# ScalarE copies the next tile's turned probabilities earlier in its step, and each weight piece is split over two steps

## What was changed

ScalarE's step gets a new order. The first half of the turned probabilities is copied a step ahead in the program (tile t+1 at the end of step t, where it was tile t near the start of step t). Squares, second norm and quantising come behind that copy. The float16 copy of the hidden rows (`h_high`) goes from the second norm's step to the middle of the next step. A piece's two ScalarE operations are parted: the high half in one step, the scaling in place in the next, both ahead of the exponent. The piece's loads and GpSimd's subtraction move one step earlier. No engine's operations change in number or size.

```diff
+        def split_piece(t, lag):
+            n, rest = divmod(t + lag, 2)
+            return n if rest == 0 and 0 <= n < NSPLIT else None
...
-                    if t % 2 == 0 and 2 <= (t + 6) // 2 < NSPLIT:
-                        split_load((t + 6) // 2)
+                    if split_piece(t, 7) is not None and split_piece(t, 7) >= 2:
+                        split_load(split_piece(t, 7))
...
-                    if t % 2 and 0 <= (t + 3) // 2 < NSPLIT:
-                        split_low((t + 3) // 2, t + 5)
+                    if split_piece(t, 4) is not None:
+                        split_low(split_piece(t, 4), t + 5)
...
                     nc.scalar.mul(high, part, up).then_inc(high_done, 1)
-                    nc.scalar.mul(part, part, up).then_inc(up_done, 1)
+
+                def split_up(n):
+                    nc.scalar.mul(raw[n % 2][:, :], raw[n % 2][:, :], splits[n][3]).then_inc(up_done, 1)
...
                 for t in steps:
-                    if pair(t, 2) is not None:
-                        squares(pair(t, 2))
-                    if tile(t):
-                        turned_probs(t, 0)
                     if pair(t, 1) is not None:
                         value_high(pair(t, 1))
...
                     if tile(t + 2):
                         query(t + 2)
+                    if pair(t, 7) is not None:
+                        h_high(pair(t, 7))
+                    if split_piece(t, 5) is not None:
+                        split_high(split_piece(t, 5))
+                    if t == -4:
+                        split_high(0)
+                    if split_piece(t, 4) is not None:
+                        split_up(split_piece(t, 4))
                     if tile(t + 1):
                         exponent(t + 1)
...
                     if tile(t + 3):
                         key_scales(t + 3)
+                    if tile(t + 1):
+                        turned_probs(t + 1, 0)
+                    if pair(t, 2) is not None:
+                        squares(pair(t, 2))
+                    if pair(t, 6) is not None:
+                        second_norm(pair(t, 6))
                     if pair(t, 3) is not None:
                         quantise_out(pair(t, 3))
-                    if t % 2 and 0 <= (t + 3) // 2 < NSPLIT:
-                        split_high((t + 3) // 2)
-                    if pair(t, 6) is not None:
-                        second_norm(pair(t, 6))
-                        h_high(pair(t, 6))
```

## What the kernel has to compute

```python
def bitlinear(x, w, g):
    x_norm = rmsnorm(x, g)
    x_q = x_norm + stop_gradient(activation_quant(x_norm) - x_norm)
    w_q = w + stop_gradient(weight_quant(w) - w)
    return einsum('btc,oc->bto', x_q, w_q)
...
Q, K, V = (split_heads(bitlinear(x, w, g)) for w, g in ((wq, gq), (wk, gk), (wv, gv)))
scores = einsum('bhtd,bhsd->bhts', Q, K) / math.sqrt(D_K)
attn = softmax(scores, axis=-1)
out = einsum('bhts,bhsd->bhtd', attn, V)
return bitlinear(out.transpose(0, 2, 1, 3).reshape(B, T, C), wo, go)
...
x = x + self_attention(layernorm(x), ...)
x = x + cross_attention(layernorm(x), ctx_1024, ...)
x = x + experts(layernorm(x), ...)
```

## Baseline

| | before |
|---|---|
| time, median of 3 runs | 849.64 us (849.62 to 853.33) |
| the profiled execution: its own time, its span | 846.46 us, 844.7 us |
| TensorE busy | 721.7 us, 85% of the span |
| VectorE busy | 566.7 us, 67% |
| ScalarE busy | 454.4 us, 54% |
| GpSimd busy | 388.7 us, 46% |
| stretch 110 to 130 us: TensorE, VectorE, ScalarE busy | 17.51, 16.55, 14.49 us of 20 |
| granted TensorE clock, 110 to 130 us | 0.91 |
| granted TensorE clock, 190 to 210 us | 0.66 |

### Its profile

The page is one execution under the profiler, slowest core; times in us unless marked ns, Lnnn a source line. Parts: engine busy times, 40 slices in busy tenths (PEclk is TensorE's granted clock), DMA queues, the critical chain, the costliest instruction groups (busy, mean ns, idle before and its releaser), DMA issues. The chain is left out here.

```text
span 844.7 us, 26921 instructions
## 1 busy us (share of the span) xinstructions
PE 721.7 (85%) x10796; PEld 524.5 (62%) x10796; DVE 566.7 (67%) x1049; ACT 454.4 (54%) x875; POOL 388.7 (46%) x468
## 2 busy tenths in 40 slices
PE   0399888886888899999999997998199999999993
PEld 0389877775344556656565655866157777777772
DVE  5768788853788889899989987967853333333330
ACT  0557777764776666666676765644023333333331
POOL 0212222222586555555566656620056656666653
PEclk9959999996899999999999998999599999999998
DMA  9311222321565767476658772719939998789892
GB/s 324 114 50 47 53 54 64 66 56 33 132 192 157 185 128 175 133 179 169 187 138 200 191 194 79 237 36 414 361 82 159 148 147 136 145 145 141 149 135 39
DMA packets 192472, 121.92 MB, mean 144 GB/s; under 512 B 140800, under 2 KB 172800, under 8 KB 192224
## 3 DMA queue, kind: packets, MB, share of 16 engines
q1 hardware_dynamic: 178928, 103.54, 50.2%
q0 software_dynamic: 7488, 9.32, 7.0%
q10 hardware_dynamic: 5936, 7.34, 2.5%
HBM read 61.04 MB, written 27.00 MB: 104 GB/s over the span
## 5 line engine op out<-in xcount | busy, mean ns | idle before, releaser
L1796 DVE SCALAR_TENSOR_TENSOR f_slot_work<-psu,f_slot_work 128x688 f32<-128x688 f32 x39 | 34.1, 875 | 108.2 <-PE psu L1867 108.2
L1392 PE MATMUL xbank_a<-arena,x_o 128*128 128x256 f16 x768 | 96.1, 276 | 3.3 <-DVE x_o L1199 2.3
L1614 POOL DMA_INDIRECT out_dram<-f_y,f_to x39 | 62.2, 1595 | 67.9 <-DMA out_dram<-f_y,f_to 56.8
L1392 PEld LDWEIGHTS xbank_a<-arena,x_o 128*128 128x128 f16 x768 | 73.3, 99 | 25.6 <-DVE x_o L1199 9.1
L1296 PE MATMUL xbank_qk<-arena 128*128 128x512 f16 x336 | 83.5, 385 | 5.4 <-PEq L188 4.3
L1883 PE MATMUL fbank<-arena,f_slot_work 128*128 x663 | 78.8, 273 | 3.0 <-DMA f_slot_work<-hid_hl 3.0
L1867 PE MATMUL psg<-wgu,f_slot_work 128*128 x468 | 74.6, 309 | 1.2 <-DMA f_slot_work<-rows_in 0.8
L1867 PE MATMUL psu<-wgu,f_slot_work 128*128 x468 | 74.6, 309 | 0.0
L1883 PEld LDWEIGHTS fbank<-arena,f_slot_work 128*128 128x128 f16 x663 | 64.5, 98 | 14.1 <-issue 3.9
L1664 ACT CAST hid_hl<-f_slot_work 128x688 f16<-128x688 f32 x39 | 29.8, 765 | 77.3 <-DVE f_slot_work L1796 75.4
L998 ACT ACTIVATE sqq<-xbank_qk 128x512 f32<-128x512 f32 x56 | 33.4, 596 | 55.8 <-PE xbank_qk L1296 55.8
(11 more groups left out here) (288 smaller groups left out, 1764.7 us busy)
## 6 DMA issues: line engine op xcount, KB each, us to landing
arena<-in_wx SPq DMA_DIRECT2D x51, 256.0 KB, 3.1
wgu<-w_hl SPq DMA_DIRECT2D x2, 5504.0 KB, 25.7
ao<-key_norms SPq DMA_DIRECT2D x64, 128.0 KB, 3.5
w_hl<-cT SPq DMA_DIRECT2D x28, 256.0 KB, 2.3
w_hl<-x_pair SPq DMA_DIRECT2D x23, 256.0 KB, 2.2
ao<-in_wx SPq DMA_DIRECT2D x10, 256.0 KB, 3.1
w_hl<-ao SPq DMA_DIRECT2D x10, 256.0 KB, 2.1
x_sb<-in_x SPq DMA_DIRECT2D x4, 512.0 KB, 9.6
```

What stands on the lines that cost most here:

```text
L1392: last = nc.tensor.matmul(acc[t // 2][:, (t % 2) * C:(t % 2 + 1) * C], o_hl[h % 2][:, a, at:at + P], wvo[:, b, e, :], start=(e == 0 and j ...
L1614: nc.gpsimd.indirect_dma_start(out=dram["out_rows"], out_offset=bass.IndirectOffsetOnAxis(ap=to[n % 2][:, 0:1], axis=0), in_=y[n % 2][:, : ...
L1796: nc.vector.scalar_tensor_tensor(out=h3, in0=psu[:, :].rearrange("p (c n) -> p c n", c=2)[:, :, 0:FH], scalar=HID_UP / (H_UP * W_UP), in1= ...
```

## Measured

Run time went up by 0.58%.

The change made the kernel slower: the ratio of its times to those of the kernel before is 1.0058, with a 95% interval of 1.0036 to 1.0080, about 4.9 us. The medians are 852.14 us (20 runs, 846.13 to 857.84) and 848.85 us (20 runs, 839.13 to 853.33). Single executions of either kernel differ by more than that, so a trace shows where time goes, and only the ratio says how much of it is the change's. The medians count every run, the ratios only those within 1.5% of the fastest of their kernel; the means of all twenty runs each give 1.0053.

What follows compares the result with a forecast made beforehand. No engine alone, but a self-attention loop over VectorE, ScalarE and TensorE, was taken as the limit. 18.6 + 2.8 - 9.4 - 2.8 - 7.7 = 1.5 us saved, about a microsecond more from slack, gave 847 us (838.5 to 856).

Steps and rivals of the forecast that it cites:

- a wait of TensorE that would go: Self-attention, seven even steps: TensorE's wait until ScalarE has copied the first half out would go, 18.6 us in all.
- an earlier last piece: End of the block: GpSimd's last subtraction finished at 211.60, VectorE at 208.76; pieces a step earlier save 2.8 us.
- new waits of VectorE: Self-attention: hidden rows waiting for the second norm cost 9.4 and 2.8 us, rounding waiting for quantising 7.7 us.
- a lean to faster: Whole kernel: essentially a draw at 847 us; faster by over 0.5% 0.36, within 0.5% 0.37, slower by over 0.5% 0.27.
- the late norm: Odd steps: hidden rows start 3.1 us later; 9.4 us lost in steps 7, 9, 11, 1.4 each in 13 and 15.
- late quantising: Seven odd steps: quantising behind the copy holds VectorE's rounding by about 1.1 us each, 7.7 us lost.
- The way to a slower end that the prediction named: Odd steps: late hidden rows and high half before exponent outweigh even-step gains, clock falling; about 855 us; slower by over 0.5%: 0.27.

## Afterwards

### Why the prediction saw the waits and got the sum wrong

The main cause of the slower kernel is two waits that the new order of ScalarE's program gives to VectorE. The second norm and the output's quantising were put behind a copy that can only run after TensorE's next turn. VectorE needs their results in the middle of its own program, and its next tile's preparation, scores and subtraction come behind. The changed kernel waits there 19.5 and 9.2 us. With both operations put back ahead of the copy, and all else of the change kept, the kernel took 0.9925 (0.9886 to 0.9965) of the time before, where the whole change took 1.0058 (1.0036 to 1.0080). The two late operations thus cost about 1.3%, 11 us, and the rest of the change gains 0.75%, 6.4 us. The other way round, the kernel before with the norm made late, and only the float16 copy of the hidden rows after it, took 1.0112 (1.0075 to 1.0149). Each operation put back alone brought the ratio to 1.0002 and 0.9995, about half each; neither by itself is clear of the scatter.

The prediction set 18.6 us for a wait of TensorE that would go and 2.8 us for an earlier last piece against 19.9 us of new waits of VectorE, and came out 1.5 us ahead, with a lean to faster. Its waits were the right ones, the direction was not.

- That TensorE's 18.6 us of waiting for the copy would go was right: no such wait is left in the changed kernel.
- That the late norm would push VectorE's hidden rows 3.1 us back was right in mechanism and a little small: they started 4.54 us after the turn's beginning instead of 0.84, that is 3.7 us later. The turn in front of them took 1.77 us where 1.13 had been reckoned. Steps 7, 9 and 11 grew by 3.8, 4.0 and 3.9 us, 11.7 in all, against the 9.4 forecast; step 13 grew by 1.3, against 1.4. Step 5, where no norm is due, grew by 1.9 us, which the prediction had at nothing and no run explains.
- That late quantising would hold VectorE's rounding by about 1.1 us in seven steps, 7.7 us, was about right: 9.2 us of waiting in six.
- What failed is the step that counted the full 18.6 us, and 2.8 us for the earlier last piece, as time saved. With both late operations put back ahead of the copy, so that only the gains are left, the change gained 6.4 us in the timed runs (3.0 to 9.7 by the interval), not 21.4. In the profiled executions the stretch from the turn of tile 5 to the cross-attention fell from 116.2 to 105.0 us, by 11.2, and that one was 7.4 us faster than its kernel's median; the waits for the copy in that stretch, steps 6 to 14, add up to 15.4. A wait taken from TensorE is time saved only until something else becomes the last to arrive. In that kernel TensorE's output products wait 5.6 us for the second copy, where it was 1.4, and its turns 5.0 us for the exponent, where it was 2.2: of the 18.6 us, 7.0 came back as other waits of TensorE. No run has the early copy alone, so the 6.4 us belong to it together with the moved squares, hidden copy and pieces.
- The losses, 19.9 us in the sum, came to about 11 us in the timed runs and to 18.9 us between the same two traces (124.0 and 105.0 us from the turn of tile 5 on). Whether they were too large stays open; the gains fell short by either measure. By the timed runs both sides of the sum were too large and partly cancel, so that 847 us came as near to 852.14 as it did is luck.
- The 2.8 us at the end didn't come. GpSimd's last subtraction moved forward, to 202.79 us, but the last pair's hidden rows had waited 3.81 us for the late norm, and the block ended with their transposes: the cross-attention started at 215.76 us instead of 211.96. Only 0.6 us came off the stretch from the turn of tile 15 on.
- The way to a slower end that the prediction named, odd steps stretched by more than the even steps give back with a falling clock, is what happened, with one part of it wrong: the high half ahead of the exponent has no share that can be seen (with the pieces moved behind everything, the ratio was 1.0064). The clock did fall, from 0.86 to 0.74 between 110 and 210 us. Extra products that raised it to 0.88 left the odd steps at 12.3 to 13.1 us and the ratio at 1.0130, but they cost time themselves; with both operations put back the clock was 0.85 from 110 to 190 us, below the 0.91 of before, and the kernel was faster than before. So the clock isn't the main cause, and what it adds to the two waits stays open.

Two notes of the Trainium skill bear on this. "TensorE: Matmul & The Clock Gate" lists ScalarE's and VectorE's queues, in the table at its head, as strictly first in, first out. The trace agrees: while VectorE stood 4.16 us before its hidden rows, no later operation of it ran. "Perfetto Trace Analysis", section Identifying the Most-Contended Engine, advises to work first on the engine with the highest occupancy, and to judge TensorE's headroom by the share of its peak that is used and by its weight loads' busy share. In the kernel before, from 110 to 130 us, the matmuls were busy 17.51 of 20 us, but the weight loads 16.07 and VectorE 16.55, about level. That fits the outcome: closing TensorE's gaps at VectorE's cost made the kernel slower, 1.0058.

### What to carry to other kernels

When an operation is moved behind one that waits for another engine, it inherits that wait, and so does whoever needs its result: list for each moved operation who needs its result and where in that engine's program, before counting the wait that goes. An operation whose inputs are ready early (here the norm and the quantising) belongs ahead of the one that has to wait, however short it is. And a wait seen in the profile need not come back as time: 18.6 us of it went here, 6.4 us were gained. Look for the next-latest arrival before counting the whole.

### What the runs showed of the hardware

A higher granted clock and a shorter time came apart: 0.88 with the change and extra products, which took 1.14 us in a step, and 1.0130 of the time; 0.74 with the change alone and 1.0058. TensorE's lower level did lengthen what it ran in it: in the changed kernel with the norm put back, a turn of 32 products took 1.97 us instead of 1.15, the scores 2.80 instead of 1.72.

The same order of work can meet the lower level at different places from one execution to the next. In the kernel before, the clock was 0.58 from 50 to 70 us and tile 5 was turned at 95.73 us; in the same kernel with the norm made late, whose order is the same up to there, it was 1.00 and 91.07 us. That is 4.7 us, as much as the whole measured effect of the change, in a single trace.
